# A GNN kernel whose source nodes find their edge rows by a join with the sorted destinations, on 196 edge columns

### Which function is being tuned?

```python
def _rgcn_layer(x, src, dst, etype, w_rel, w_root, bias):
    seg = dst * R + etype
    s = segment_sum(x[src], seg, n * R).reshape(n, R, d)
    cnt = segment_sum(ones, seg, n * R).reshape(n, R, 1)
    agg = einsum(s / max(cnt, 1), w_rel)     # block diagonal w_rel in layers 0 and 1, full in layer 2
    return agg + x @ w_root + bias

def reference(x, src, dst, edge_type_50, ...):   # x (100000, 64), 25000 edges, 50 relations, dst sorted
    neigh = segment_sum(x[src], dst, 100000)
    h = relu(((1 + eps) * x + neigh) @ W1 + b1) @ W2 + b2
    h = relu(batch_norm(h, gamma, beta))         # statistics over all nodes
    x = layernorm(x + (x + h))
    h = relu(rgcn(x, ..., w0)); h = relu(rgcn(h, ..., w1)); h = rgcn(h, ..., w2)
    return layernorm(x + h)
```

### Which lines change?

The node table, its 400 one-hot matmuls, its store and the 200 lookups are gone. The row of a source node is found by a join instead: for each column of 128 source nodes TensorE spreads them along the free axis, VectorE compares them with the first destination of each partition (`join_heads`), a matmul with the differences of neighbouring partitions' rows brings each source its partition's destinations, and VectorE finds the equal one (`join_match`). Two columns are one item, 98 items, spread over the first 75 counting steps. The edges now fill 196 columns (TC) and the slots 220 (TSC), and the indirect DMAs of the last columns are left out; tiles keep 200 and 224. All node groups but 94 now run after the edge stage (DENSE_ONLY 4, so EARLY is 0), and the slot indices are computed at edge group 20 instead of after group 24. The branch that sorts unsorted edges changes too, and isn't taken here.

```diff
+TC = -(-E // (P * 4)) * 4
+PE_FULL, PE_REST = divmod(E, TC)
+PADS, SPARE = P * TC - E, 4
+SORT_T = 4
+SORT_G = TC // SORT_T
 ...
+TSC = -(-(E // HP + R) // 2)
 ...
-DENSE_ONLY = 1
+DENSE_ONLY = 4
 ...
-HOT_STEPS = 75
-TABLE_STEP = HOT_STEPS + 2
+PAIRS = TC // 2
+JOIN_STEPS = 75
+JOINED_STEP = JOIN_STEPS + 2
+INDEX_STEP = 20
 ...
+        def landed(n, ring, groups, short):
+
+            return 16 * sum(T - (short if m % groups == groups - 1 else 0) for m in range(n % ring, n + 1, ring))
 ...
+            ts(src1[:, :], srci[:, :], 1.0, None, ALU.add)
+            ts(heads[:, :], dsti[:, 0:1], 1.0, None, ALU.add)
+            ts(join_rows[:, TE:TE + 1], edge1[:, 0:1], -1.0, None, ALU.add)
             step(dve.memset(rec[:, :, :], 0.0), "dst_clamped")
+            step(stt(join_rows[:, 0:TE], dsti[:, :], 1.0, last[:, :], ALU.add, ALU.mult), "join_ready")
 ...
-            ts(lo_i[:, :], dsti[:, :], BLOCK - 1, None, ALU.bitwise_and)
-            step(ts(hi_i[:, :], dsti[:, :], BLOCK.bit_length() - 1, None, ALU.logical_shift_right))
-            dve.tensor_copy(block_lo[:, :], lo_i[:, :])
-            step(dve.tensor_copy(block_hi[:, :], hi_i[:, :]))
+            dve.wait_ge(s_pe, 5)
+            dve.tensor_copy(src_turn[:, 0:P], bank[6][:, 0:P])
+            dve.tensor_copy(src_turn[0:TE - P, P:2 * P], bank[6][0:TE - P, P:2 * P])
+            step(dve.tensor_copy(join_rows[:, :], bank[7][:, 0:TE + 1]), "join_set")
 ...
+            def join_heads(m):
+                dve.wait_ge(spread, m + 1)
+                if m >= 2:
+                    dve.wait_ge(rows_met, 2 * m - 2)
+                ts(reached[m % 2][:, :], bank[6][:, :], heads[:, 0:1], None, ALU.is_ge).then_inc(heads_met, 1)
+
+            def join_match(q):
+                dve.wait_ge(rows_met, q + 1)
+                for k in range(2):
+                    t, lo = 2 * q + k, k * (TE + 1)
+                    if q or k:
+                        dve.wait_ge(pair_done, 3 * q + k)
+                    stt(match[:, :], bank[7][:, lo:lo + TE], src1[:, t:t + 1], column1[:, :], ALU.is_equal, ALU.mult,
+                        accum_out=at_column[:, t:t + 1]).then_inc(pair_done, 1)
+                dve.tensor_copy(at_row[:, 2 * q:2 * q + 2],
+                                bank[7][:, 0:2 * TE + 2].rearrange("p (k w) -> p k w", k=2)[:, :, TE]).then_inc(pair_done, 1)
+
+            def positions():
+                dve.wait_ge(pair_done, 3 * PAIRS)
+                step(tt(at_row[:, 0:TC], at_row[:, 0:TC], at_column[:, 0:TC], ALU.add))
+                step(stt(rec[:, 0:TC, 1], at_column[:, 0:TC], 0.0, at_row[:, 0:TC], ALU.is_gt, ALU.mult), "records_ready")
+
             def stat_step(k):
                 if k < COUNT_ALL:
                     prepare(k)
-                for t in hot_tiles(k):
-                    if t >= 4:
-                        dve.wait_ge(hot_used, t - 3)
-                    ts(hot_hi[t % 4][:, :], iota_hi[:, :], block_hi[:, t:t + 1], None, ALU.is_equal)
-                    ts(hot_lo[t % 4], iota_lo[:, :], block_lo[:, t:t + 1], None, ALU.is_equal).then_inc(hot_made, 1)
+                for i in join_items(k):
+                    if i >= 2:
+                        join_match(i - 2)
+                    if i % 2 == 0 and i < PAIRS:
+                        join_heads(i // 2)
 ...
-            def table():
-                n = BLOCKS
-                cums, marks = [wide[h][0:n, 0:W] for h in range(2)], [wide[2 + h][0:n, 0:W] for h in range(2)]
-                dve.wait_ge(hot_used, TE)
-                for h in range(2):
-                    ins = dve.tensor_copy(marks[h], bank[6 + h][0:n, :])
-                step(ins)
-                for h in range(2):
-                    step(scan(cums[h], ones[0:n, 0:1].to_broadcast([n, W]), marks[h], 0.0 if h == 0 else cums[0][:, W - 1:W],
-                              ALU.mult, ALU.add))
-                for h in range(2):
-                    ins = ts(marks[h], marks[h], 0.0, None, ALU.is_gt)
-                step(ins, "table_counted")
-                dve.wait_ge(s_pe, 5)
-                step(dve.tensor_copy(block_off[0:n, :], bank[6][0:n, 0:1]))
-                for h in range(2):
-                    ins = stt(cums[h], cums[h], block_off[0:n, 0:1], marks[h], ALU.add, ALU.mult)
-                step(ins, "table_ready")
 ...
-                    if k == TABLE_STEP:
-                        table()
+                    if k == JOINED_STEP:
+                        positions()
 ...
+                if g == INDEX_STEP:
+                    slot_indices()
                 edge(g)
-            slot_indices()
 ...
-                for k in range(T):
+                for k in range(min(T, TC - g * T)):
 ...
-            def look_up(g):
-                for k in range(T):
-                    t = g * T + k
-                    pool.indirect_dma_start(
-                        out=rec[:, t, 1:2], out_offset=None, in_=node_table[:, :],
-                        in_offset=bass.IndirectOffsetOnAxis(ap=srci[:, t:t + 1], axis=0)).then_inc(looked, 16)
-
             def to_slots(g):
-                for t in range(g * T, (g + 1) * T):
+                for t in range(g * T, min((g + 1) * T, TC)):
 ...
-            pool.wait_ge(tab_out, 16 * 2)
-            for g in range(GE):
-                look_up(g)
-            pool.wait_ge(looked, 16 * TE)
-            pool.wait_ge(s_dve, DV["sorted"])
+            pool.wait_ge(s_dve, DV["records_ready"])
 ...
+            pe.wait_ge(s_dve, DV["join_ready"])
+            pe.transpose(bank[6][:, 0:P], src1[:, 0:P], ident[:, :])
+            pe.transpose(bank[6][0:TE - P, P:2 * P], src1[:, P:TE], ident[:, :])
+            done(mm(bank[7][:, 0:TE + 1], step_up[:, :], join_rows[:, :], start=True, stop=True))
 ...
+            def join_spread(m):
+                if m:
+                    pe.wait_ge(heads_met, m)
+                else:
+                    pe.wait_ge(s_dve, DV["join_set"])
+                for j in range(4):
+                    h, t = divmod(4 * m + j, P)
+                    n = min(P, TE - h * P)
+                    ins = mm(bank[6][:, j * P:(j + 1) * P], ident[0:n, t:t + 1].to_broadcast([n, P]),
+                             src_turn[0:n, h * P:(h + 1) * P], start=True, stop=True)
+                ins.then_inc(spread, 1)
+
+            def join_fetch(q):
+                pe.wait_ge(heads_met, q // 2 + 1)
+                if q:
+                    pe.wait_ge(pair_done, 3 * q)
+                for k in range(2):
+                    j = (2 * q + k) % 4
+                    ins = mm(bank[7][:, k * (TE + 1):(k + 1) * (TE + 1)], reached[q // 2 % 2][:, j * P:(j + 1) * P],
+                             join_rows[:, :], start=True, stop=True)
+                ins.then_inc(rows_met, 1)
 ...
-                for t in hot_tiles(k):
-                    pe.wait_ge(hot_made, t + 1)
-                    for h in range(2):
-                        ins = mm(bank[6 + h][:, :], hot_hi[t % 4][:, :], hot_lo[t % 4][:, h * W:(h + 1) * W],
-                                 start=t == 0, stop=t == TE - 1)
-                    ins.then_inc(hot_used, 1)
+                for i in join_items(k):
+                    if 1 <= i <= PAIRS:
+                        join_fetch(i - 1)
+                    if i % 2 == 0 and i < PAIRS:
+                        join_spread(i // 2)
```

More of the change, by code:

```diff
@@ L89 @@
 EARLY_STEPS = 45
-HOT_STEPS = 75
-TABLE_STEP = HOT_STEPS + 2
+PAIRS = TC // 2
+JOIN_STEPS = 75
+JOINED_STEP = JOIN_STEPS + 2
+INDEX_STEP = 20
 assert ROWS == BLOCK and BLOCKS <= P
-assert EARLY_STEPS < TABLE_STEP < FREE_STEPS <= EARLY_STEPS + SU * GE + 4
-assert PE_FULL * TE == E and REST * T + GD_FULL * ROWS == N and HALF <= P and DENSE_ONLY > 0
+assert EARLY_STEPS < JOINED_STEP < FREE_STEPS <= EARLY_STEPS + SU * GE + 4
+assert PE_FULL == P - 1 and TE - TC < T and TS - TSC < T and PADS % SPARE == 0 and REST * T + GD_FULL * ROWS == N and HALF <= P and DENSE_ONLY > 0
 def iters(n, u):
@@ L193, in build @@
         edge1 = sb("edge1", [P, TE])
+        count1 = sb("count1", [P, TE])
         zeros = sb("zeros", [P, HALF * REC])
@@ L227, in build @@
         edge_s = rec[:, :, :].bitcast(I32)
-        ring_q = sb("ring_q", [P, T, 4], I32)
+        ring_q = sb("ring_q", [P, SORT_T, 4], I32)
         long_open = sb("long_open", [1, 1], I32)
@@ L266, in build @@
         total = sb("total", [P, 2])
[L267 to L272, removed]
+        step_up = sb("step_up", [P, P])
+        column1 = sb("column1", [P, TE])
+        src1 = sb("src1", [P, TE])
+        src_turn = sb("src_turn", [P, 2 * P])
+        heads = sb("heads", [P, 1])
+        join_rows = sb("join_rows", [P, TE + 1])
+        at_column = sb("at_column", [P, TE])
+        at_row = sb("at_row", [P, TE])
+        match = sb("match", [P, TE])
         primer = sb("primer", [1, 32])
@@ L283, in build @@
         open_pos = sb("open_pos", [P, 1], I32)
-        idx_a = sb("idx_a", [P, T], I32)
+        idx_a = sb("idx_a", [P, SORT_T], I32)
```

(119 more changed lines are left out.)

55 lines of the change are left out of this document (24 added, 31 removed).

### Where does the old version spend its time?

One profiled execution on the slowest core, in us unless ns is written; L12 is line 12 of the kernel. 1 busy time (PEld: TensorE's weight loads), 2 busy tenths in 40 slices (PEclk: granted clock), 3 DMA queues, 4 the chain that ended last, 5 costly groups with the idle time before them and its releaser, 6 DMA issues. The chain is left out here.

```text
span 3099.2 us, 31644 instructions
## 1 busy us (share of the span) xinstructions
PE 1571.3 (51%) x7551; PEld 1070.5 (35%) x7551; DVE 1882.3 (61%) x6795; ACT 696.3 (22%) x1433; POOL 2292.2 (74%) x2317
## 2 busy tenths in 40 slices
PE   0198987835561057564454566544477764450000
PEld 0044443314440035443343444443355543340000
DVE  7866865637992045446674454566588886666441
ACT  0043343412220024331112333211133331110000
POOL 7777777777777677767776777677677767775776
PEclk9999999967875568886776887777699996775555
DMA  5588897734563067544333655433265642222110
GB/s 122 132 266 252 263 277 228 226 116 129 174 184 79 9 196 203 162 130 117 83 93 100 175 160 163 111 90 86 68 173 164 179 133 65 66 53 60 48 42 19
DMA packets 343830, 418.13 MB, mean 135 GB/s; under 512 B 86955, under 2 KB 186364, under 8 KB 343516
## 3 DMA queue, kind: packets, MB, share of 16 engines
q1 hardware_dynamic: 223952, 269.70, 29.7%
q0 software_dynamic: 73040, 61.58, 9.6%
q10 hardware_dynamic: 46652, 84.82, 8.4%
HBM read 270.02 MB, written 190.89 MB: 149 GB/s over the span
## 5 line engine op out<-in xcount | busy, mean ns | idle before, releaser
L1422 POOL DMA_INDIRECT gath<-msg_rows,addr_i x600 | 597.1, 995 | 220.8 <-issue 208.4
L1411 POOL DMA_INDIRECT wide<-rows,row_i x448 | 451.2, 1007 | 138.7 <-issue 135.9
L1689 PE MATMUL bank<-ident,vr 128*128 128x128 f32 (+1 forms) x392 | 86.0, 359 | 563.7 <-DVE vr L850 563.5
L1456 ACT ACTIVATE lns<-lns,const 128x8 f32<-128x8 f32 (+1 forms) x267 | 79.9, 299 | 1208.2 <-DVE lns L833 1208.0
L990 DVE SCALAR_TENSOR_TENSOR vr<-vr,keep,gath 128x64 f32<-128x64 f32 x597 | 170.7, 286 | 207.9 <-DMA gath<-msg_rows,addr_i 189.0
L1411 POOL DMA_INDIRECT wide<-rows,first_i x224 | 219.7, 981 | 74.8 <-issue 67.7
L1436 POOL DMA_INDIRECT out_dram<-vr,last_i x200 | 206.4, 1032 | 83.1 <-issue 60.7
L1689 PEld LDWEIGHTS bank<-ident,vr 128*128 128x128 f32 (+1 forms) x392 | 56.8, 180 | 584.8 <-DVE vr L850 584.7
L1365 POOL DMA_INDIRECT rec<-node_table,srci x200 | 201.2, 1006 | 63.8 <-issue 63.8
L1371 POOL DMA_INDIRECT slot_records<-rec,addr_i x200 | 194.7, 974 | 65.4 <-issue 63.4
L974 DVE TENSOR_TENSOR ring_d<-bank,inv 128x256 f32<-128x256 f32 x168 | 66.5, 419 | 232.0 <-PE bank L1882 217.3
(11 more groups left out here) (289 smaller groups left out, 4331.7 us busy)
## 6 DMA issues: line engine op xcount, KB each, us to landing
tile_w<-rel_all SPq DMA_DIRECT2D x448, 96.0 KB
rel_w<-tile_w SPq DMA_DIRECT2D x168, 256.0 KB, 4.3
xr<-in_x_dram SPq DMA_DIRECT2D x101, 256.0 KB, 4.9
node_hid<-aT ACTq DMA_DIRECT2D x97, 256.0 KB
xr<-node_hid SPq DMA_DIRECT2D x94, 256.0 KB, 4.5
out_dram<-orow SPq DMA_DIRECT2D x94, 256.0 KB
msg_rows<-ring_d SPq DMA_DIRECT2D x84, 256.0 KB
rows<-ring_s ACTq DMA_DIRECT2D x56, 256.0 KB, 3.8
```

The lines of the kernel that those rows point to most:

```text
L1411: pool.indirect_dma_start(out=wide[b][:, k * D:(k + 1) * D], out_offset=None, in_=rows_of[l][:, :], in_offset=bass.IndirectOffsetOnAxis(ap ...
L1422: pool.indirect_dma_start(out=gath[b][:, k * D:(k + 1) * D], out_offset=None, in_=padded_msgs[:, :], in_offset=bass.IndirectOffsetOnAxis(a ...
L1689: ins = pe.transpose(dest[:, j * p:(j + 1) * p], rows[0:p, j * P:(j + 1) * P], ident[0:p, 0:p])
```

### What were the times without the change?

| | before |
|---|---|
| median of 3 runs | 3097.36 us (3095.92 to 3101.79) |
| the profiled execution, its span | 3101.02 us, 3099.2 us |
| busy: PE, DVE, ACT, POOL | 51%, 61%, 22%, 74% of the span |
| granted TensorE clock, mean | 0.79 |
| chain that ended last | POOL 22%, issue 8%, DVE 4%, DMA 2%, PE 1%, ACT 1% |
| x gathers, L1357 | 400 DMAs, 22.8 to 544.9 us |
| messages, L1422 | x600, 597.1 us busy, 220.8 us idle before, 208.4 of it "issue" |
| output scatter, L1436 | x200, 206.4 us busy, 83.1 us idle before |

### What did the forecast say?

The prediction took GpSimd's indirect DMAs, with the lookups ahead of layer 0, to bound the kernel where the change acts. It summed 135 + 37 - 25 = 147 us gained, to 2950 us, between 2900 and 3005 us.

### What happened to the run time?

New time over old: 0.9712, so faster.

| | before | after |
|---|---|---|
| median | 3098.19 us (4 runs) | 3008.64 us (3005.18 to 3014.62, 4 runs) |
| ratio after / before | | 0.9712, 95% interval 0.9694 to 0.973 |
| span of the profiled execution | 3099.2 us | 3007.6 us |
| busy: PE, DVE, ACT, POOL | 51%, 61%, 22%, 74% | 53%, 62%, 23%, 68% |
| counting steps end (VectorE) | 642.9 us | 717.5 us |

The kernel became 89.5 us faster, 2.9%. 147 us had been forecast.

The account below looks back on a forecast made before the run.

Parts of the forecast that it names:

- the bound: GpSimd where the change acts: 200 lookups in 263.5 us set when layer 0's fetches start, 1079.9 us.
- the direction: Whole kernel: faster by over 0.2% at chance 0.94, within 0.2% at 0.02, slower at 0.04.
- the 28 DMAs of the left-out columns: GpSimd's three slot fetches, three message gathers and output scatter: 28 DMAs fewer at 1.3 us each, 37 us gained.
- The join: TensorE and VectorE in the counting steps: matmuls swapped and items passed between engines, so counting ends 25 us later.
- The three early node groups: VectorE ahead of the edge stage: no longer there, some 35 us from 689.41 us on saved.
- the 135 us forecast for this start: Start of layer 0: near 945 us instead of 1079.9 us, 135 us gained.
- The record scatter: GpSimd, without lookups: records scattered from about 537 us and back near 800 us.
- The stall behind four node groups: GpSimd after the edge stage: the fetch ring fills while four node groups run, about 25 us lost.
- The strongest way to the other side: Join items: passes between engines lie bare, 6 us for each of 98; about 3140 us; slower had chance 0.04.

### Why was the prediction wrong: the bound and the direction were right, the sum was some 57 us too large?

**Main cause of the measured outcome.** Before the change 200 lookups (263.5 us) stood on GpSimd ahead of the record scatter, and layer 0 waited for them until 1079.9 us while VectorE, done with the edge stage at 954.6 us, idled 121.34 us. Without them layer 0 started at 967.0 us, as soon as the edge stage's rows were stored. With 196 one-word indirect DMAs put back in that place, and the slot indices behind the edge stage, layer 0 started at 1098.3 us and the kernel took 3127.1 us (one run) instead of 3008.6 us. That the lookups were the bound and that the edge stage would be the next one was forecast, and was right. So was the direction: 3008.64 us is 2.9% faster, but 58.6 us above the 2950 us forecast and 3.6 us above the upper end of the range, 3005 us.

**The step that failed most: the 28 DMAs of the left-out columns.** The forecast took 37 us for them, on the ground that GpSimd's pace sets the layers. It sets how long GpSimd is at a stage (a slot fetch, a message gather), but not when the stage's last group is worked off. GpSimd's seven stages did get 41.5 us shorter, and its six idle times between them 30.3 us longer. A stage ends with the step in hand: beside its last groups VectorE and TensorE do a node group, and the last group of edges or slots waits for that step's instructions, however early its columns have come. VectorE at the end of layer 0's message gathers, kernel after (start us, us, [idle before, releaser]):

```profile
1554.63 1.11 DVE L845 BATCH_NORM_STATS2 st<-orow 128x6 f32<-128x64 f32 x8
...
1557.32 0.69 DVE L870 TENSOR_TENSOR orow<-orow,lns 128x512 f32<-128x512 f32 x1
1558.04 0.69 DVE L873 TENSOR_TENSOR orow<-orow,lnb 128x512 f32<-128x512 f32 x1
1558.65 2.52 DVE L1014 SCALAR_TENSOR_TENSOR vr<-vr,keep,gath 128x64 f32<-128x64 f32 x8
1561.21 0.69 DVE L1020 TENSOR_TENSOR agg<-bank,vr 128x512 f32<-128x512 f32 x1
```

VectorE is at a node group (L845 to L873) until 1558.65 us, and only then, with no wait for data, the last edge group is joined (L1014), although GpSimd had issued its last gather at 1551.48 us. The slot fetches end in the same way: layer 0's last fetch was issued at 1279.7 us, and TensorE turned the last slot group from 1288.71 us on, again without a wait:

```profile
1288.71 0.60 PE L1903 MATMUL bank<-ident,wide 128*128 128x128 f32 x4
```

Before the change the last edge group had waited 0.61 us for the gather:

```profile
1641.28 2.53 DVE L990 SCALAR_TENSOR_TENSOR vr<-vr,keep,gath 128x64 f32<-128x64 f32 x8 [0.61 <-DMA gath<-msg_rows,addr_i]
```

With 24 of the 28 DMAs put back the kernel took 3008.32 us, and 3008.64 us without them: they were worth nothing that can be measured. The other four, those of the output scatter, can be worth at most the 4.7 us by which it got shorter. The two traces leave 11.2 us between the stages' gain and the gaps' loss: 4.7 us are the scatter's, and the other 6.5 us are not the columns', since with the 24 DMAs put back the six stages were still 6.5 us shorter than before the change, with as many DMAs. Why they were is open.

**The join, forecast at 25 us of longer counting, cost 75 us of it, and 30 us of the time.** Two things were undersized, TensorE's work and the hand-off. A float32 matmul is two instructions, so that the 392 matmuls of the join are 784 instructions, not 392 of 280 ns or a little more. They kept TensorE busy for 140.4 us, where the 400 matmuls that they replaced had taken 57.7 + 52.2 = 109.9 us, and not 400 times their mean of some 390 ns, for they overlap. So work was added and not removed. (VectorE's match took 426 ns and a read of the accumulator, 0.46 us from start to start, not 0.39 us.) The hand-off: two items with one spread take 6.56 us from one comparison to the next (301.11 to 307.67 us in the trace), of which VectorE waits 2.85 us for the spread. In TensorE's order the spread stands behind a fetch, and the fetches waited 53.0 us in all for VectorE's matches, as here:

```profile
302.89 0.92 PE L1725 MATMUL bank<-join_rows,ring_s 128*128 128x201 f32 x4 [1.82 <-DVE match L715]
```

With the spread ahead of the fetch and all else alike counting ended 36 us earlier and the kernel took 2978.2 us. What makes up the other half of the 75 us, TensorE's added work or the hand-offs that are left, no run separates. But a longer counting is not passed on in full: with the join left out counting ended 75 us earlier and the kernel took 2978.6 us, only 30 us less, because SyncE was issuing weight copies until 696.2 us and the edge stage's loads stood behind them. This queue was not in the forecast.

**The three early node groups, forecast at 35 us, were that.** They cost some 35 us before, and 37.6 us when put back. What the forecast left out is the 33.28 us for which VectorE had waited in front of them: the longer counting filled 30 us of it. So the edge stage's end moved by 75 - 30 - 35 = +10 us, from 954.6 to 964.2 us (75 us of longer counting, less the 30 us of wait that it filled, less the 35 us of the three groups). The forecast had this end, and with it the start of layer 0, near 945 us. Of the 135 us forecast for this start, 113 came. The record scatter, forecast to begin at about 537 us, began at 574.4 us; with 128.2 us of idle time behind it this cost nothing.

**The stall behind four node groups, forecast at 25 us, was 33 us.** GpSimd fills four buffers in 40.3 us and then waits for the first slot group to be turned; VectorE's four node groups, with their waits for TensorE, last from 964.2 to 1017.1 us, the slots' scales follow, and TensorE turns the first group at 1038.96 us. With only one group behind the edge stage the stall was 7.5 us, and layer 0 started 37.6 us later. Right in kind, 8 us too small.

**The sum.** Forecast: 135 - 25 + 37 = 147 us. Measured: 113 - 33 + 11 = 91 us in the traces, 89.5 us in the medians. **The strongest way to the other side**, bare hand-offs of 6 us for each of the 98 items, the edge stage past 1130 us and a time of about 3140 us, did not come: two items take 6.56 us, and they overlap with the counting steps.

### What carries over to other kernels?

When the bounding engine loses work ahead of a join of several engines, the start of what follows is set by the next to last arrival; read that arrival, and the wait in front of it, before pricing the gain. Work cut from the end of a stage was worth no more than the last group's wait for its data, 0.61 us here: look for a wait on that DMA in the last group, and beyond it the cut turns into a longer gap. When two in-order engines hand work to and fro, put in each queue what needs no answer ahead of what does: here two swapped lines were worth 30 us.

### What did the runs show of the hardware?

- A float32 matmul shows as two instructions. From the start of one 128x512 float32 matmul (its two instructions in one row) to the start of the next pass 0.86 us (304.08 to 304.94 us, where the granted clock is 1.00, the level of 2.4 GHz); from the start of a bf16 matmul of 512 columns to the next start pass 0.21 us (1298.47 to 1298.68 us, at the same clock): a factor of four.

```profile
304.08 1.02 PE L1748 MATMUL bank<-aT,w 128*128 128x512 f32 x2
304.94 1.12 PE L1755 MATMUL bank<-xT,w 128*128 128x512 f32 x2
```

```profile
1298.47 0.38 PE L1737 MATMUL bank<-bias,pick 128*128 128x512 bf16 x1
1298.68 1.05 PE L1739 MATMUL bank<-w2n,xr 128*128 128x128 f32 x8
```

  The Trainium skill, FP8 and Floating Point Precision, "TensorE Precision Notes", says that true FP32 takes four passes through the array; the factor agrees. Someone who counts float32 matmuls in the code should double their number before pricing them by a profile's mean.
- VectorE's match with an accumulated sum is two instructions: 426 ns and then 83 ns to read the accumulator, 16.3 us for 196 of them.

```profile
L715 DVE SCALAR_TENSOR_TENSOR match<-bank,src,column x196: 406/426/427, 160.1 to 504.5; 128x200 f32<-128x200 f32 x196
L715 DVE DVE_READ_ACCUMULATOR match<-bank,src,column x196: 80/83/85, 160.4 to 504.9; 128x1 f32 x196
```

- SyncE took 1.34 us to issue one weight copy whose source row comes from a register (87 in 116.37 us in the kernel without the join), while the plain loads behind them start some 0.4 us apart (697.08, 697.45 us). Whether the register, the copy's shape or something else takes the time, no run separates. A queue of such copies was a bound of its own for the loads behind them, though SyncE does no work that counts as busy.
